# Normalising and turning x in its final slots, and the order of VectorE's work in each attention step

**Profiler page.** One profiled execution on the slowest core, in us unless ns is written; L12 is line 12 of the kernel. 1 busy time (PEld: TensorE's weight loads), 2 busy tenths in 40 slices (PEclk: granted clock), 3 DMA queues, 4 the chain that ended last, 5 costly groups with the idle time before them and its releaser, 6 DMA issues.

```text
span 4752.4 us, 59811 instructions; the slowest of 8 cores (4732.2 to 4752.4 us)
## 1 busy us (share of the span) xinstructions
PE 3645.7 (77%) x19186; PEld 1713.9 (36%) x19536; DVE 1515.9 (32%) x4653; ACT 1369.3 (29%) x2526; POOL 200.7 (4%) x380
## 2 busy tenths in 40 slices
PE   2347888888888888599999998343589999999500
PEld 2234444444444444244444443000234444444200
DVE  3433555555555555200000001777310000000287
ACT  1113555555555555211111112222011111111100
POOL 0000000000000000000000000111000000000122
PEclk8568999999999999799999998555789999999855
DMA  4222111111111110622222223665012222222377
GB/s 83 54 54 45 37 32 37 32 40 28 41 28 41 28 41 19 194 54 54 54 53 52 50 50 72 138 143 122 3 29 54 55 54 53 46 54 54 112 235 240
DMA packets 162545, 316.00 MB, mean 66 GB/s; under 512 B 19650, under 2 KB 117954, under 8 KB 147010
## 3 DMA queue, kind: packets, MB, share of 16 engines
q0 software_dynamic: 41856, 159.68, 18.6%
q1 hardware_dynamic: 120386, 152.47, 9.8%
HBM read 354.28 MB, written 100.66 MB: 96 GB/s over the span
## 4 chain that ended last, share of the span: by engine, by line
PE 62%; DVE 14%; DVEq 7%; DMA 7%; issue 6%; ACT 4%; SPq 0%; ACTq 0%; POOLq 0%; another core or an unknown queue 0%
PE PS L589 19%; PE PS L529 19%; PE PS L453 11%; DMA AR<-xin 3%; PE PS L473 3%; DMA AR<-xh 2%; DVE bnst L772 2%; PE PS L513 2%; PE PS L496 2%; DVEq L910 2%; PE PS L516 1%; DVE AR L913 1%; ACT AR L649 1%; DVE AR L911 1%; DVE BIG L870 1%
## 5 line engine op out<-in xcount | busy, mean ns | idle before, releaser
L453 PE MATMUL PS<-BIG,wcol 128*128 128x512 bf16 x3938 | 989.0, 391 | 8.4
L529 PE MATMUL PS<-BIG,wcol 128*128 128x512 bf16 x4010 | 896.0, 380 | 39.2 <-DMA BIG<-s_o 30.3
L589 PE MATMUL PS<-BIG,wcol 128*128 128x512 bf16 x4005 | 906.0, 382 | 8.9 <-DVE PS L901 2.9
L742 DVE TENSOR_TENSOR AR<-AR 32x512 f32<-32x512 f32 (+1 forms) x12 | 8.2, 680 | 1986.3 <-ACT AR L607 1986.3
L529 PEld LDWEIGHTS PS<-BIG,wcol 128*128 128x128 bf16 x4096 | 390.2, 98 | 539.2 <-issue 86.4
L589 PEld LDWEIGHTS PS<-BIG,wcol 128*128 128x128 bf16 x4096 | 391.0, 98 | 516.3 <-issue 66.3
L453 PEld LDWEIGHTS PS<-BIG,wcol 128*128 128x128 bf16 x4096 | 399.4, 100 | 401.6 <-issue 54.2
L669 ACT ACTIVATE AR<-PS 128x512 bf16<-128x512 f32 x704 | 372.0, 598 | 368.2 <-PE PS L473 359.7
L730 ACT ACTIVATE AR<-PS,bbase_sb 128x512 bf16<-128x512 f32 x128 | 87.9, 687 | 825.7 <-PE PS L594 825.7
L689 ACT CAST AR<-PS 128x512 bf16<-128x512 f32 x128 | 74.9, 585 | 838.2 <-PE PS L529 838.2
L422 PE MATMUL PS<-ident,AR 128*128 128x128 bf16 x640 | 76.3, 304 | 251.0 <-DVE BIG L791 136.0
(11 more groups left out here) (122 smaller groups left out, 2802.0 us busy)
## 6 DMA issues: line engine op xcount, KB each, us to landing
wcol<-wb POOLq DMA_DIRECT2D x32, 1056.0 KB, 8.6
wcol<-wq POOLq DMA_DIRECT2D x32, 1024.0 KB, 8.7
wcol<-wo POOLq DMA_DIRECT2D x32, 1024.0 KB, 8.8
AR<-xh POOLq DMA_DIRECT2D x20, 1024.0 KB, 8.2
s_o<-AR SPq DMA_DIRECT2D x32, 512.0 KB, 2.6
BIG<-s_o SPq DMA_DIRECT2D x4, 4096.0 KB, 36.0
s_at<-AR SPq DMA_DIRECT2D x128, 128.0 KB, 1.8
AR<-xin POOLq DMA_DIRECT2D x128, 128.0 KB, 5.7
```

Source lines behind the costliest of these rows:

```text
L453: mm = pe.matmul(psQ[i % 2], wcol[h % 2][:, c * 128:(c + 1) * 128], XN[:, c * 2048 + i * 512: c * 2048 + i * 512 + 512], start=(c == 0), s ...
L529: mm = pe.matmul(psA[:, qs * 512:qs * 512 + 512], wcol[ot % 2][:, c * 128:(c + 1) * 128], XN[:, c * 2048 + qs * 512: c * 2048 + qs * 512 + ...
L589: pe.matmul(bank, wcol[ot % 2][:, c * 128:(c + 1) * 128], XN[:, c * 2048 + qs * 512: c * 2048 + qs * 512 + 512], start=(c == 0), stop=False)
```

**Timings so far.**

| what | value |
|---|---|
| median of 2 runs | 4777.47 us (4756.88 to 4798.05) |
| the profiled execution, time and span | 4754.0 us, span 4752.4 us |
| spans of the 8 cores | 4732.2 to 4752.4 us |
| TensorE busy | 3645.7 us (77%) |
| VectorE busy | 1515.9 us (32%) |
| ScalarE busy | 1369.3 us (29%) |
| GpSimd busy | 200.7 us (4%) |
| mean granted clock of TensorE, profiled core | 0.879 |

**Task.**

```python
x = x + layernorm(attn(layernorm(x)))      # x: (2, 8192, 4096), 32 heads of 128
x = x + layernorm(ffn(layernorm(x)))

def attn(x):
    Q = (x @ Wq.T).reshape(B, S, H, DH).transpose(0, 2, 1, 3)
    K, V = x @ Wk.T, x @ Wv.T               # one head of K and V for all 32
    Qr, Kr = rope(Q), rope(K)
    for i in range(0, S, 256):              # windows of 512 keys
        a = sigmoid(Qr[:, :, i:i+512] @ Kr[i:i+512].T * SCALE)
        wout = (a / a.sum(-1)) @ V[i:i+512]
        # the first 256 rows are blended linearly with the window before
    return out @ Wo.T
```

**Modification.**

- Each tile is loaded into a slot of its own in BIG (the four outer tiles take slots 12 to 15, which tiles 16 to 19 use later), scaled there, and its transposes are copied back over it, by ScalarE alone. BIG is now ordered tile by tile; K, Q matmuls read four slots at a stride. Six loads are under way.
- The standard deviation's inverse is a power of -0.5 on GpSimd, which also issues the loads; ScalarE's square root and VectorE's reciprocal are gone.
- Four transposes' groups have a PSUM bank each. V is made tile by tile, one tile behind the transposes; K by blocks, and from block 2 on a quarter of head 0's Q behind it.
- In the head loop VectorE's iteration was: rotation of Q, blending (g - 3), copy of O's transposes (g - 5). It is now: copy (g - 6), blending (g - 3), rotation of Q.

```diff
-BLOCKS = [(0, 2, 0, 1536), (2, 2, 18, 1792)] + [(4 + 4 * s, 4, 2 + 4 * s, 512 * s) for s in range(4)]
+SLOTS = [12, 13, 14, 15] + list(range(16))
 NTILE = 20
+BLOCKS = [(0, 2, 0), (2, 2, 18)] + [(4 + 4 * s, 4, 2 + 4 * s) for s in range(4)]
+BLOCK_END = {n0 + nt - 1: blk for blk, (n0, nt, kt0) in enumerate(BLOCKS)}
+AHEAD = 6
...
-        xt = [AR1[:, i * 4096:(i + 1) * 4096] for i in range(2)]
+        tiles = BIG.rearrange("p (t c q) -> p t c q", t=16, c=NCH)
+        xt = [BIG[:, i * 4096:(i + 1) * 4096] for i in SLOTS]
         wk_sb = AR2[:, 0:4096]
-        wv_sb = AR2[:, 4096:8192]
+        wv_sb = AR1[:, 0:4096]
...
+        kst = [AR1[:, 4096 + i * 1024:4608 + i * 1024] for i in range(2)]
+        ksh = [AR1[:, 4608 + i * 1024:5120 + i * 1024] for i in range(2)]
...
+            def inverse(n):
+                gp.wait_ge(mv_dv, n + 1)
+                gp.tensor_tensor(rstd[n % 2][:], mv[n % 2][:, 1:2], half_sb[:], op=OP.pow).then_inc(rs_gp, 1)
             for n in range(NTILE):
-                if n >= 2:
-                    gp.wait_ge(tr_pe, 4 * (n - 1))
-                gp.dma_start(out=xt[n % 2], in_=xh.ap()[TILES[n]]).then_inc(x_ld[n % 2], 16)
+                if n >= AHEAD:
+                    inverse(n - AHEAD)
+                if n == 16:
+                    gp.wait_ge(v_pe, 4)
+                    gp.wait_ge(k_pe, 2)
+                gp.dma_start(out=xt[n], in_=xh.ap()[TILES[n]]).then_inc(x_ld[n % 8], 16)
                 if n == 1:
+                    gp.dma_start(out=wv_sb, in_=wv.ap()).then_inc(s_gpc, 16)
                     gp.dma_start(out=wk_sb, in_=wk.ap()).then_inc(s_gpc, 16)
-                    gp.dma_start(out=wv_sb, in_=wv.ap()).then_inc(s_gpc, 16)
-            for ot in range(H):
+                if n == 5:
+                    gp.dma_start(out=wcol[0][:, 0:D], in_=wq.ap()[0]).then_inc(wq_ld[0], 16)
+            for n in range(NTILE - AHEAD, NTILE):
+                inverse(n)
+            for ot in range(1, H):
...
+            def turn(n):
+                pe.wait_ge(xn_dv, n + 1)
+                for g in range(4):
+                    if n >= 1:
+                        pe.wait_ge(ev_ac, 4 * (n - 1) + g + 1)
+                    for i in range(8):
+                        c = 8 * g + i
+                        tr = pe.transpose(psT[g][:, i * 128:(i + 1) * 128],
+                                          xt[n][:, c * 128:(c + 1) * 128], ident[:])
+                    tr.then_inc(tr_pe, 1)
+            def values(n):
+                if n == 0:
                     pe.wait_ge(s_gpc, 16 * 2)
+                pe.wait_ge(ev_ac, 4 * n + 4)
+                if n >= 1:
+                    pe.wait_ge(v_ac, n)
+                for c in range(NCH):
+                    mm = pe.matmul(psV, xt[n][:, c * 128:(c + 1) * 128], wv_sb[:, c * 128:(c + 1) * 128],
+                                   start=(c == 0), stop=(c == NCH - 1))
+                mm.then_inc(v_pe, 1)
+            def keys(blk):
+                n0, nt, kt0 = BLOCKS[blk]
+                t0 = SLOTS[n0]
                 if blk >= 1:
+                    pe.wait_ge(k_ac, blk)
+                for c in range(NCH):
+                    mm = pe.matmul(psK[:, 0:128 * nt].rearrange("p (t q) -> p t q", t=nt),
+                                   wk_sb[:, c * 128:(c + 1) * 128], tiles[:, t0:t0 + nt, c, :],
+                                   start=(c == 0), stop=(c == NCH - 1))
+                mm.then_inc(k_pe, 1)
...
-                    mm = pe.matmul(psQ[i % 2], wcol[h % 2][:, c * 128:(c + 1) * 128],
-                                   XN[:, c * 2048 + i * 512: c * 2048 + i * 512 + 512],
+                    ps = psQ0[i % 2] if h == 0 else psQ[i % 2]
+                    mm = pe.matmul(ps.rearrange("p (t q) -> p t q", t=4), wcol[h % 2][:, c * 128:(c + 1) * 128],
+                                   tiles[:, 4 * i:4 * i + 4, c, :],
...
-            query(0, 0, QMM)
+            for n in range(NTILE + 1):
+                if n < NTILE:
+                    turn(n)
+                if n >= 1:
+                    values(n - 1)
+                    if n - 1 in BLOCK_END:
+                        blk = BLOCK_END[n - 1]
+                        keys(blk)
+                        if blk >= 2:
+                            query(0, NCH * (blk - 2), NCH * (blk - 1))
             pe.wait_ge(k_dv, len(BLOCKS))
-            pe.wait_ge(kv_ac, len(BLOCKS))
+            pe.wait_ge(v_ac, NTILE)
+            pe.wait_ge(q_ac, NQS)
...
+            def turned(n):
+                for g in range(4):
+                    ac.wait_ge(tr_pe, 4 * n + g + 1)
+                    ac.copy(xt[n][:, 1024 * g:1024 * (g + 1)], psT[g]).then_inc(ev_ac, 1)
+            def value(n):
+                ac.wait_ge(v_pe, n + 1)
+                ac.copy(V3[:, TILES[n], 0:128], psV).then_inc(v_ac, 1)
+            def keys(blk):
+                n0, nt, kt0 = BLOCKS[blk]
                 w = 128 * nt
+                ac.wait_ge(k_pe, blk + 1)
+                if blk >= 2:
+                    ac.wait_ge(k_dv, blk - 1)
+                ac.copy(kst[blk % 2][:, 0:w], psK[:, 0:w])
+                ac.copy(ksh[blk % 2][0:64, 0:w], psK[64:128, 0:w])
+                ac.copy(ksh[blk % 2][64:128, 0:w], psK[0:64, 0:w]).then_inc(k_ac, 1)
...
+            for n in range(NTILE + 1):
+                if n < NTILE:
+                    turned(n)
+                if n >= 1:
+                    value(n - 1)
+                    if n - 1 in BLOCK_END:
+                        blk = BLOCK_END[n - 1]
+                        keys(blk)
+                        if blk >= 2:
+                            query(blk - 2)
...
+            def normalise(n):
+                r = rstd[n % 2]
+                v.wait_ge(x_ld[n % 8], 16 * (n // 8 + 1))
                 for i in range(8):
+                    v.bn_stats(bnst[n % 2][:, i * 6:(i + 1) * 6], xt[n][:, i * 512:(i + 1) * 512])
+                v.drain()
+                v.bn_aggr(mv[n % 2][:], bnst[n % 2][:])
+                v.drain()
+                v.tensor_scalar_add(mv[n % 2][:, 1:2], mv[n % 2][:, 1:2], EPS).then_inc(mv_dv, 1)
+                v.wait_ge(rs_gp, n + 1)
+                v.tensor_scalar(xt[n], xt[n], mv[n % 2][:, 0:1], r[:],
+                                op0=OP.subtract, op1=OP.mult).then_inc(xn_dv, 1)
+            def keys(blk):
+                n0, nt, kt0 = BLOCKS[blk]
                 w = 128 * nt
+                v.wait_ge(k_ac, blk + 1)
+                rope(Kr[:, kt0 * 128:kt0 * 128 + w], kst[blk % 2][:, 0:w], ksh[blk % 2][:, 0:w],
                      kt0 * 128).then_inc(k_dv, 1)
...
-            for t in range(NQS):
-                query(t)
+            for n in range(NTILE + 3):
+                if n < NTILE:
+                    normalise(n)
+                if n - 3 in BLOCK_END:
+                    blk = BLOCK_END[n - 3]
+                    keys(blk)
+                    if blk >= 2:
+                        query(blk - 2)
             den3 = den.ap().rearrange("p (e s) -> p e s", e=2)
             rat3 = rat.ap().rearrange("p (e s) -> p e s", e=2)
             for g in range(GSTEPS + 6):
-                if g < GSTEPS:
-                    for t in q_ends(g):
-                        query(t)
+                y = pv_index(g - 6)
+                if y is not None:
+                    hp, j = (g - 6) // NB, (g - 6) % NB
+                    v.wait_ge(ot_pe, y + 1)
+                    if j == 0 and hp >= 2:
+                        v.wait_ge(o_st[hp % 2], 16 * (hp // 2))
+                    v.tensor_copy(oT[hp % 2][:, 256 * j:256 * j + 256], psO).then_inc(ot_dv, 1)
                 y = pv_index(g - 3)
                 if y is not None:
                     j = (g - 3) % NB
@@ -836,13 +875,9 @@
                                                      op0=OP.mult, op1=OP.add)
                     ins.then_inc(od_dv, 1)
                     v.drain()
-                y = pv_index(g - 5)
-                if y is not None:
-                    hp, j = (g - 5) // NB, (g - 5) % NB
-                    v.wait_ge(ot_pe, y + 1)
-                    if j == 0 and hp >= 2:
-                        v.wait_ge(o_st[hp % 2], 16 * (hp // 2))
-                    v.tensor_copy(oT[hp % 2][:, 256 * j:256 * j + 256], psO).then_inc(ot_dv, 1)
+                if g < GSTEPS:
+                    for t in q_ends(g):
+                        query(t)
             v.wait_ge(nv_ac, 16 * H)
             v.wait_ge(ot_pe, 8 * H)
...
```

More of the change, by code:

```diff
@@ L148, in build_nc @@
         bthr2 = sb("bthr2", (33, 1), F32)
+        half_sb = sb("half_sb", (128, 1), F32)
         eps_sb = sb("eps_sb", (128, 1), F32)
@@ L153, in build_nc @@
         mv = [sb(f"mv{i}", (128, 2), F32) for i in range(2)]
-        sd = [sb(f"sd{i}", (128, 1), F32) for i in range(2)]
         rstd = [sb(f"rstd{i}", (128, 1), F32) for i in range(2)]
@@ L174, in build_nc @@
         PSb = PS.ap().bitcast(BF16)
-        psT = [PSb[:, i * 1024:(i + 1) * 1024] for i in range(2)]
```

(51 more changed lines are left out.)

**Forecast.** TensorE waiting for VectorE was taken to bound both opening and head loop. 4777 - 185 (opening) - 165 (wait for O's copy) = about 4427, with some clock returned 4415 us; range 4330 to 4540 us.

**Outcome.** Faster: a run takes 9.0% less time than it did.

The changed kernel takes 4336.6 to 4341.9 us, the kernel before 4750.9 to 4798.1 us (four of five at most 4762.0): a ratio of 0.9105, 95% interval 0.9062 to 0.9148, some 420 us less. Both sets leave out executions in which the cores of one die ran at a lower granted clock than the others (0.77 to 0.86 in place of 0.90 for the changed kernel); the medians over all of them are 4635.8 and 4872.7 us. The profiled execution took 4339.7 us, its span is 4338.1 us.

What follows compares the result with a forecast made beforehand.

Steps and rivals of the forecast that it cites:

- the mechanism in the head loop: Head loop: blending fills VectorE's wait for ScalarE's casts, so O's copy comes about 3 us earlier; mean wait 1.9 us.
- the new pace: Opening: VectorE sets the pace at about 9 us per tile, twenty tiles from about 40 us ending near 225 us.
- the clock in the head loop: Head loop: a little returned from TensorE's clock of 0.97, moving the forecast from about 4427 to 4415 us.
- Opening: Stage before the head loop: the loop starts near 255 us, not 440, saving 185 us.
- Head loop, the wait: Head loop: 165 of the 192 us TensorE waits for the copy of O's transposes come back.
- The reference time: Whole kernel: 4777 us before the change, from which the forecast savings were subtracted.
- The other side, query matmuls slowed by reading four runs of 128 columns: Query matmuls: 0.1 us more each over 4096 adds 410 us, ending near 4820 us; slower by over 2% given 0.03.

**Why the prediction came true, and what it mis-sized.**

Forecast were 4415 us (4330 to 4540); measured were 4339 us (ratio 0.9105, interval 0.9062 to 0.9148). The direction held, and so did the mechanism in the head loop. In the opening the new pace was foreseen, but not all of what set the old one. The profiled spans differ by 414 us where 362 were forecast, and the term most at fault is the clock in the head loop, with 42 of those 52 us.

The main cause of the gain is the order of VectorE's work in the head loop: rotating Q behind the blending and no longer ahead of it is worth 226 us. The other 195 us are the opening, where a ring of load, VectorE and two PSUM banks was opened (149 us when it was put back, 206 us with the block order of K, V and Q as well).

- **Opening, forecast 185 us, measured 195.** The prediction made VectorE the pace of the new opening at about 9 us per tile. The first transposes start at 55.3 us and the last at 226.0, 9.0 us for each of 19 tiles: 4.8 us of statistics, 1.4 us of scaling, 0.8 us of waiting for GpSimd's power, 0.7 us of waiting for ScalarE's casts, and the rest small operations and rotations. The first score came at 246.9 us, forecast 255. In part two errors cancelled there. VectorE was to begin at about 40 us and began at 47.4, as the nine constants that ScalarE's first instruction needs had landed at 45.5 us in place of 36.2 beside the six loads (at 36.5 with two loads under way again); and from the last transposes to the first score it was 21 us, not 30.
- **What brought it.** The prediction named slots, loads ahead, evictions off VectorE and K, V and Q between the tiles without a share for each, and did not name the four PSUM banks at all. The runs showed that no single edit of those undone alone does it. Undone alone, the loads (two under way, tied to the transposes) cost 36 us, VectorE's evictions 14 us, the block order of K, V and Q 15.5 us. The first two together cost 46 us; with the transposes also back on two PSUM banks 149 us; with the block order as well 206 us, more than the 195 gained. The main cause of the slow opening is a ring: a load waited for the last transposes of the tile two before, these for VectorE's copy out of one of two banks, that copy stood in VectorE's queue behind the statistics of the tile between, and those waited for their own load. A turn took 15.8 us in the kernel before and 16.8 us with the ring put back, where a tile takes 9.0 in the changed kernel. The ring was shown open at one link only, the banks: four in place of two brought 103 us, with loads tied and VectorE evicting. Two banks with the loads ahead, or with ScalarE evicting alone, were not tried, and the shares depend on the order in which the edits are undone: the block order cost 15.5 us alone and 57 us on top of the ring. The layout and GpSimd's power by themselves saved nothing: with all else put back, the head loop started at 452.7 us, in the kernel before at 441.8. TensorE's granted clock over the transposes rose from 0.64 to 0.92; its share in the 195 us was not separated.
- **Head loop, the wait.** Forecast: 165 of 192.3 us back, because blending moves into the time in which VectorE waited for ScalarE's casts. Measured: 192.3 us of waiting became 20.2, so 172 us. With VectorE's old order put back and all else left as changed, the wait was 193.5 us in 100 pieces and the kernel took 4562 to 4566 us: the order alone is worth 226 us.
- **Head loop, the clock: the term that was mis-sized.** The prediction gave "some clock" 12 us. The loop became 226 us shorter, 54 more than the waits. With the old order the granted clock was 0.97 in the body of the loop, with the new one 1.00; an estimate from these is 0.03 of 1500 us, 45 us, most of the 54. With VectorE's old order alone put back, the loop's same 8,575 matmuls were busy for 1309.6 us, against 1250.9 in the changed kernel: 59 us, with nothing else changed. The kernel before shows it behind a single wait, in stretches around it (length, busy time of TensorE, its loads, VectorE, ScalarE, GpSimd, then clock, DMA share, GB/s):

```profile
1002.00:1006.00 4.00, 4.00 (x30) 2.18 (x28) 1.44 (x5) 3.33 (x7) 0.53 (x1) 1.00 0.35 33
1006.00:1008.90 2.90, 0.01 (x1) 0.02 (x1) 2.31 (x10) 0.00 (x0) 0.00 (x0) 1.00 0.93 189
1008.90:1014.00 5.10, 5.04 (x16) 2.06 (x18) 2.42 (x10) 1.08 (x2) 0.00 (x0) 0.67 0.35 72
1014.00:1018.00 4.00, 4.00 (x24) 2.02 (x23) 0.29 (x1) 2.91 (x6) 0.00 (x0) 1.00 0.00 0
```

  TensorE stood for 2.9 us and the 5.1 us behind it ran at a mean of 0.67, that is partly at 1.2 GHz; at 1.00 they would have taken an estimated 5.1 x 0.67 = 3.4 us. So this wait cost 2.9 + 1.7 us. The Trainium skill ("TensorE: Matmul & The Clock Gate", "Wait — 56ns, not 53.3ns?") gives 426.7 ns from one matmul of 512 columns to the next at 1.2 GHz and 215.7 ns at 2.4. The trace agrees: weight loads behind this wait start at 1010.19, 1010.62 and 1011.05 us, 0.43 us apart, and six such matmuls just ahead of it took 1.46 us, the last one's 0.38 included, so 0.22 us apart.

```profile
1010.19 0.15 PEld L453 LDWEIGHTS PS<-BIG,wcol 128*128 128x128 bf16 x1 [0.28 <-issue]
1010.62 0.15 PEld L453 LDWEIGHTS PS<-BIG,wcol 128*128 128x128 bf16 x1 [0.28 <-issue]
1011.05 0.15 PEld L453 LDWEIGHTS PS<-BIG,wcol 128*128 128x128 bf16 x1 [0.28 <-issue]
```

- **The reference time.** The sum began at 4777 us, the median of 4757 and 4798; four of the five comparable executions lie between 4751 and 4762. That put the forecast about 20 us too high, and the terms some 50 more: 10 in the opening, 7 in the wait and 42 in the clock, less 6.5 that the stages behind the loop took longer.
- **The other side, query matmuls slowed by reading four runs of 128 columns.** It did not happen: their median is 379 ns before and after, and with the old order put back on the new layout the loop took 1503.8 us against 1499.6.

**What to carry to other kernels.**

When the chain of waits names a small copy on an engine that is half idle, look at what stands ahead of it in that engine's queue and what that waits for; changing places in the queue was worth 226 us here without an instruction removed. Price a wait of TensorE together with the slower clock behind it: here 172 us of waiting brought 226 us. And look for rings of load, in-order engine and PSUM bank: their links don't add up, so that edits which cost 36 and 14 us alone and 46 together cost 149 once the banks close the ring.

**What was not expected of the hardware.**

In the profiled execution the head loop ran at a granted clock of 1.00 while TensorE was busy for 398.12 of 400 us, with all eight cores at the same work. Six loads under way took a median of 15.0 us each from issue to landing against 8.2 us with two buffers, and still never held the statistics up (0.0 us); but they held up the start, as the nine constants, issued on another queue, had landed at 45.5 us in place of 36.2, and with two loads under way again at 36.5. The power of -0.5 on GpSimd took 0.56 us for 128 values, and VectorE waited 0.82 us for it in each tile.
